# Batch softmax attention: the sums of units 3 and 9 of every sixteen go from VectorE to TensorE

**Trace summary.** The page is one execution under the profiler, slowest core; times in us unless marked ns, Lnnn a source line. Parts: engine busy times, 40 slices in busy tenths (PEclk is TensorE's granted clock), DMA queues, the critical chain, the costliest instruction groups (busy, mean ns, idle before and its releaser), DMA issues. The chain is left out here.

```text
span 2546.7 us, 52147 instructions; the slowest of 8 cores (2532.0 to 2546.7 us)
## 1 busy us (share of the span) xinstructions
PE 2117.3 (83%) x17798; PEld 1346.8 (53%) x17798; DVE 1898.4 (75%) x3434; ACT 1788.9 (70%) x3808; POOL 1339.0 (53%) x949
## 2 busy tenths in 40 slices
PE   5888999989898987677777777698899999999856
PEld 2444444444444443444444444366677777777633
DVE  4777777777777774599999999722777777777642
ACT  4888888888888973566667676533777778777613
POOL 5644554444554410588888888710654545544320
PEclk8999999999999998899999999888999999999967
DMA  7999999999999991301101010040233233232200
GB/s 202 312 317 291 293 293 297 298 290 300 293 298 293 297 306 48 54 2 18 27 11 33 4 24 2 10 130 1 75 94 93 56 99 96 59 97 57 60 1 5
DMA packets 205602, 352.43 MB, mean 138 GB/s; under 512 B 27766, under 2 KB 55292, under 8 KB 203580
## 3 DMA queue, kind: packets, MB, share of 16 engines
q1 hardware_dynamic: 198700, 337.96, 45.2%
q10 hardware_dynamic: 6640, 11.15, 1.4%
HBM read 161.84 MB, written 142.87 MB: 120 GB/s over the span
## 5 line engine op out<-in xcount | busy, mean ns | idle before, releaser
L667 POOL TENSOR_TENSOR l1a_prob<-l1a_ex,l1a_rec 128x1024 f32<-128x1024 f32 x256 | 514.7, 2011 | 86.8 <-ACT l1a_rec L624 85.9
L1158 DVE CUSTOM_DVE_ANT_0 l0a_ex<-l0a_ring_psum,l0a_rel 128x512 f32<-128x512 f32 x512 | 350.7, 686 | 199.9 <-PE l0a_ring_psum L974 157.7
L1118 ACT ACTIVATE l0a_pc<-l0a_pps_psum 128x640 f32<-128x640 f32 x512 | 355.1, 695 | 94.8 <-PE l0a_pps_psum L963 92.4
L1111 ACT ACTIVATE l0a_ex<-l0a_ex,l0a_ntop 128x512 f32<-128x512 f32 x512 | 366.7, 717 | 39.3 <-DVE l0a_ntop L1158 30.1
L616 ACT ACTIVATE l1a_ex<-l1a_s_psum 128x1024 f32<-128x1024 f32 x256 | 262.7, 1026 | 178.6 <-PE l1a_s_psum L531 178.3
L1165 DVE COPY l0a_et<-l0a_ring_psum 128x512 f32<-128x512 f32 x512 | 352.1, 688 | 5.8 <-PE l0a_ring_psum L981 3.2
L981 PE MATMUL l0a_ring_psum<-model_ident,l0a_ex 128*128 128x128 f32 x2048 | 314.1, 276 | 36.9 <-DVE l0a_ntop L1158 33.5
L884 POOL TENSOR_SCALAR l0a_own_k<-l0a_kk,l0a_marks 128x512 f16<-128x512 f16 x128 | 199.5, 1564 | 247.0 <-PE l0a_ring_psum L974 246.9
L581 DVE TENSOR_REDUCE l1a_top<-l1a_s_psum 128x128 bf16<-128x1024 f32 x256 | 310.1, 1212 | 8.1 <-PE l1a_s_psum L524 8.1
L588 DVE TENSOR_REDUCE l1a_total<-l1a_ex 128x128 f32<-128x1024 f32 x256 | 308.8, 1206 | 2.4 <-ACT l1a_ex L616 2.4
L981 PEld LDWEIGHTS l0a_ring_psum<-model_ident,l0a_ex 128*128 128x128 f32 x2048 | 236.1, 141 | 104.2 <-DVE l0a_ntop L1158 48.6
(11 more groups left out here) (369 smaller groups left out, 4326.9 us busy)
## 6 DMA issues: line engine op xcount, KB each, us to landing
scratch<-l0a_pc SPq DMA_DIRECT2D x512, 272.0 KB, 5.1
l0a_rel<-scratch SPq DMA_DIRECT2D x128, 1024.0 KB, 8.9
l2fw_swapped<-l2fw_raw SPq DMA_DIRECT2D x384, 64.0 KB, 2.0
l2f_vev<-model_xt SPq DMA_DIRECT2D x96, 64.0 KB, 2.0
l2fw_wqkv<-in_L_ffn_Wqkv ACTq DMA_DIRECT2D x3, 1536.0 KB, 8.1
l1fw_w<-in_L_ffn_w SPq DMA_DIRECT2D x16, 256.0 KB, 4.7
l2f_wqkv<-in_L_ffn_Wqkv ACTq DMA_DIRECT2D x2, 1536.0 KB, 9.0
l2f_vev<-model_xt SPq DMA_DIRECT2D x144, 16.0 KB, 1.8
```

The costliest lines, as they stand in the source:

```text
L667: nc.gpsimd.tensor_tensor(prob[n % PROBS][:].rearrange("p b q -> p q b"), ex[n % EXS][:], rec[n % EXS][:].rearrange("p (q b) -> p q b", b= ...
L1111: nc.scalar.activation(ex[g % EXS][t][:], ex[g % EXS][t][:], ACT.Exp, scale=-1.0, bias=ntop[:, g % 2, t:t + 1]).then_inc(ex_ready, 1)
L1118: nc.scalar.activation(pc[g % KEPT][:, t, :], p_ps[t % 2][:, first_col:first_col + WIN], ACT.Copy).then_inc(pc_ready, 1)
L1158: nc.vector.tensor_tensor_reduce(ex[g % EXS][t][:], ring[content_place(TB * g + t) % RING][:], rel[g % RINGS][:, t, :], 1.0, 3.0e38, ALU.a ...
```

**Old kernel.**

| what | value |
|---|---|
| median of 3 runs | 2552.28 us (2550.35 to 2560.53) |
| profiled execution, its own time | 2548.67 us |
| span of its slowest core (core 7) | 2546.7 us |
| spans of the 8 cores | 2532.0 to 2546.7 us |
| mean granted TensorE clock, core 7 | 0.953 |
| TensorE matmul busy in the span | 2117.3 us (83%) |
| VectorE busy | 1898.4 us (75%) |
| ScalarE busy | 1788.9 us (70%) |
| GpSimd busy | 1339.0 us (53%) |
| this attention on core 7 | begins at 1022.8 us, first unit before 1100 us, last one after 1600 us |

**Reference program.**

```python
Q, K, V = (heads of x @ w_q, x @ w_k, x @ w_v)      # 16 heads of 8 features, 8 batches, 512 rows
scores = jnp.einsum('bhqd,bhkd->bhqk', Q, K)
attn = jax.nn.softmax(scores / SCALE, axis=0)
vals = jnp.einsum('bhqk,bhkd->bhqd', attn, V)
```

**Change tried.** In each run of sixteen units, units 3 and 9 ("held") write their exponentials batch by batch into buffers of their own, and TensorE sums the eight batches with eight products by the identity, two of them in each of four consecutive turns of its loop, into an unused quarter of the other output tile. VectorE leaves out `total_of` for them. Their reciprocal, probabilities and value products come as the ninth and fifteenth of the run (places 8 and 14), so ScalarE takes no reciprocal in one turn of each run and two in the last. `VALUE_LAG` goes from 2 to 3.

```diff
-    SLOTS, EXS, PROBS, VALUE_LAG = 3, 4, 4, 2
+    SLOTS, EXS, PROBS, VALUE_LAG = 3, 4, 4, 3
...
+    HELD, SUM_AFTER, SUM_STEPS, FILL_AT = (3, 9), 2, 4, (9, 10, 15, 16)
+    ORDER = (0, 1, 2, 4, 5, 6, 7, 8, 3, 10, 11, 12, 13, 14, 9, 15)
+    TAKEN = (1, 1, 1, 0, 1, 1, 1, 1, 1, 1, 1, 1, 1, 1, 1, 2)
...
+    def taken_at(n):
+
+        first = n // RUN * RUN + sum(TAKEN[:n % RUN])
+        return range(first, first + TAKEN[n % RUN])
...
+        held_ex = [sb(f"held_ex{u}", [P, B, P]) for u in range(len(HELD))]
...
+        held_of = lambda n: held_ex[held_rank(n) % len(HELD)]
+        sum_of = lambda n: o_ps[(n // RUN + 1) % 2][:, 0, P:2 * P]
...
-                def values(n):
-                    g, q, c, k = place(n)
-                    run = n // RUN
-                    pe.wait_ge(prob_ready, n + 1)
+                def values(i):
+                    g, q, c, k = place(unit_of(i))
+                    run = i // RUN
+                    pe.wait_ge(prob_ready, i + 1)
                     if k == 0 and q == 0:
                         pe.wait_ge(v_filled, g * MEMBERS + c + 1)
-                    if n % RUN == 0 and run >= 2:
+                    if i % RUN == 0 and run >= 2:
                         pe.wait_ge(o_ready, run - 1)
                     for b in range(B):
                         j = b % HALF
                         last = nc.tensor.matmul(o_ps[run % 2][j * ROWS:(j + 1) * ROWS, b // HALF, 0:P], own_v[c][:, b * TB + k, :],
-                                                prob[n % PROBS][:, b, :], start=(n % RUN == 0 and b < HALF),
-                                                stop=(n % RUN == RUN - 1), skip_group_check=True)
+                                                prob[i % PROBS][:, b, :], start=(i % RUN == 0 and b < HALF),
+                                                stop=(i % RUN == RUN - 1), skip_group_check=True)
                     last.then_inc(pv_ready, 1)
+
+                def batch_sum(n, part):
+                    if part == 0:
+                        pe.wait_ge(ex_ready, n + 1)
+                        if n % RUN == HELD[0]:
+                            pe.wait_ge(o_ready, n // RUN)
+                        else:
+                            pe.wait_ge(ln_ready, index_of(n - n % RUN + HELD[0]) + 1)
+                    for b in range(part * B // SUM_STEPS, (part + 1) * B // SUM_STEPS):
+                        last = nc.tensor.matmul(sum_of(n), m.ident[:], held_ex[held_rank(n) % len(HELD)][:, b, :], start=(b == 0), stop=(b == B - 1),
+                                                skip_group_check=True)
+                    if part == SUM_STEPS - 1:
+                        last.then_inc(sum_ready, 1)
...
+                    for p in HELD:
+                        if 0 <= n < units and 0 <= n % RUN - p - SUM_AFTER < SUM_STEPS:
+                            batch_sum(n - n % RUN + p, n % RUN - p - SUM_AFTER)
                     if n >= VALUE_LAG:
-                        values(n - VALUE_LAG)
+                        for i in taken_at(n - VALUE_LAG):
+                            values(i)
...
                 def total_of(n):
+                    rank = plain_rank(n)
                     dve.wait_ge(ex_ready, n + 1)
-                    if n >= EXS:
-                        dve.wait_ge(rec_ready, n - EXS + 1)
-                    nc.vector.tensor_reduce(total[n % EXS][:], ex[n % EXS][:], AX.X,
+                    if rank >= EXS:
+                        dve.wait_ge(ln_ready, plain_index(rank - EXS) + 1)
+                    nc.vector.tensor_reduce(total[rank % EXS][:], ex[rank % EXS][:], AX.X,
                                             ALU.add).then_inc(total_ready, 1)
...
-                    total_of(n)
+                    if not held(n):
+                        total_of(n)
...
+                    if held(n) and held_rank(n) >= len(HELD):
+                        act.wait_ge(prob_ready, held_index(held_rank(n) - len(HELD)) + 1)
+                    elif not held(n) and plain_rank(n) >= EXS:
+                        act.wait_ge(prob_ready, plain_index(plain_rank(n) - EXS) + 1)
+                    if held(n):
+                        nc.scalar.activation(held_of(n)[:], s_ps[n % SLOTS][:], ACT.Exp, scale=inv_scale).then_inc(ex_ready, 1)
+                    else:
+                        nc.scalar.activation(ex[plain_rank(n) % EXS][:], s_ps[n % SLOTS][:].rearrange("p b q -> p q b"), ACT.Exp,
+                                             scale=inv_scale).then_inc(ex_ready, 1)
+
+                def recip(i):
+                    n = unit_of(i)
+                    if held(n):
+                        act.wait_ge(sum_ready, held_rank(n) + 1)
+                        nc.scalar.activation(lnt[i % EXS][:], sum_of(n), ACT.Ln).then_inc(ln_ready, 1)
+                    else:
+                        act.wait_ge(total_ready, plain_rank(n) + 1)
+                        nc.scalar.activation(lnt[i % EXS][:], total[plain_rank(n) % EXS][:], ACT.Ln).then_inc(ln_ready, 1)
+                    act.wait_ge(ln_ready, i + 1)
+                    if i >= EXS:
+                        act.wait_ge(prob_ready, i - EXS + 1)
+                    nc.scalar.activation(rec[i % EXS][:], lnt[i % EXS][:], ACT.Exp, scale=-1.0).then_inc(rec_ready, 1)
...
-                    recip(n)
+                    for i in taken_at(n):
+                        recip(i)
...
+                    for c, p in enumerate(FILL_AT):
+                        g, at = divmod(done - (TB - 1) * RUN, per_group)
+                        if 0 <= g < GROUPS - 1 and at == p:
+                            fill((g + 1) * MEMBERS + c)
...
-                for n in range(units):
-                    pool.wait_ge(rec_ready, n + 1)
-                    if n >= PROBS:
-                        pool.wait_ge(pv_ready, n - PROBS + 1)
-                    nc.gpsimd.tensor_tensor(prob[n % PROBS][:].rearrange("p b q -> p q b"), ex[n % EXS][:],
-                                            rec[n % EXS][:].rearrange("p (q b) -> p q b", b=1).broadcast_to([P, P, B]),
-                                            ALU.mult).then_inc(prob_ready, 1)
+                for i in range(units):
+                    pool.wait_ge(rec_ready, i + 1)
+                    if i >= PROBS:
+                        pool.wait_ge(pv_ready, i - PROBS + 1)
+                    n = unit_of(i)
+                    if held(n):
+                        nc.gpsimd.tensor_tensor(prob[i % PROBS][:], held_of(n)[:],
+                                                rec[i % EXS][:].rearrange("p (b q) -> p b q", b=1).broadcast_to([P, B, P]),
+                                                ALU.mult).then_inc(prob_ready, 1)
```

More of the change, by code:

```diff
@@ L428, in batch_softmax_attention, with unit_of, index_of, held @@
     units = H * TB * TB
+    HELD, SUM_AFTER, SUM_STEPS, FILL_AT = (3, 9), 2, 4, (9, 10, 15, 16)
+    ORDER = (0, 1, 2, 4, 5, 6, 7, 8, 3, 10, 11, 12, 13, 14, 9, 15)
+    TAKEN = (1, 1, 1, 0, 1, 1, 1, 1, 1, 1, 1, 1, 1, 1, 1, 2)
+    def unit_of(i):
+        return i // RUN * RUN + ORDER[i % RUN]
+    def index_of(n):
+        return n // RUN * RUN + ORDER.index(n % RUN)
+    def held(n):
+        return n % RUN in HELD
+    def plain_rank(n):
+        return n // RUN * (RUN - len(HELD)) + sum(p not in HELD for p in range(n % RUN))
+    def held_rank(n):
+        return n // RUN * len(HELD) + HELD.index(n % RUN)
+    def plain_index(rank):
+        per_run = RUN - len(HELD)
+        return index_of(rank // per_run * RUN + [p for p in range(RUN) if p not in HELD][rank % per_run])
+    def held_index(rank):
+        return index_of(rank // len(HELD) * RUN + HELD[rank % len(HELD)])
+    def taken_at(n):
+        first = n // RUN * RUN + sum(TAKEN[:n % RUN])
+        return range(first, first + TAKEN[n % RUN])
     with nc.cleanup_on_exit():
@@ L446, in batch_softmax_attention @@
         o_ps = [ps(f"o{u}", [P, 2, 2 * P]) for u in range(2)]
-        s_ready, top_ready, shifted, ex_ready, total_ready, ln_ready, rec_ready, prob_ready, pv_ready, v_filled, o_ready = (
-            sem(n) for n in ("s_ready", "top_ready", "shifted", "ex_ready", "total_ready", "ln_ready", "rec_ready", "prob_ready",
+        s_ready, top_ready, shifted, ex_ready, total_ready, sum_ready, ln_ready, rec_ready, prob_ready, pv_ready, v_filled, o_ready = (
+            sem(n) for n in ("s_ready", "top_ready", "shifted", "ex_ready", "total_ready", "sum_ready", "ln_ready", "rec_ready", "prob_ready",
                              "pv_ready", "v_filled", "o_ready"))
+        held_of = lambda n: held_ex[held_rank(n) % len(HELD)]
+        sum_of = lambda n: o_ps[(n // RUN + 1) % 2][:, 0, P:2 * P]
         fp_ps = [[s_ps[u][:, i * HALF:(i + 1) * HALF, :] for u in range(2)] for i in range(2)]
@@ L466, in last_of, with valued @@
             return g * per_group + (TB - 1) * RUN + c * TB + TB - 1
+        def valued(g, c):
+            run = (g * TB + TB - 1) * RUN
+            return max(index_of(run + c * TB + k) for k in range(TB)) + 1
```

(22 more changed lines are left out.)

**Predicted.** The prediction took VectorE, busy for all of the 100 us window, to bound the stage. Its terms, 12.5 gained less 1 for TensorE and 2 for the tail, gave 9.5 us less, about 2543 us; it forecast 2542 us, range 2522 to 2560.

**Effect.** The edit saved 0.59% of the run time.

| what | before | after |
|---|---|---|
| median of 22 runs each | 2558.72 us | 2542.15 us |
| ratio of after to before, 95% interval | | 0.9941 (0.9927 to 0.9956) |
| this attention, core 5: first maximum to output projection | 590.2 us | 580.1 us |
| its 256 units: first maximum to last maximum | 575.8 us | 563.4 us |
| its tail: last maximum to output projection | 14.4 us | 16.7 us |

What follows compares the result with a forecast made beforehand.

Steps and rivals of the forecast that it cites:

- The gain per dropped sum: On VectorE, 0.39 us for each held unit, 12.5 us in all, as the next sum waits for its exponential.
- 0.74 us of idle time: VectorE, free at 1302.64 without the held unit's sum, stands idle about 0.74 us before the next sum; nothing later recovers it.
- TensorE's identity products: Eight float32 products per held unit, two taking 0.63 us, fit TensorE's 0.63 us of idle time; 1 us taken off.
- four turns that are just full: TensorE's four turns after each held unit should cost little, as sums have 0.39 us of room; 1 us taken off.
- the feared 0.15 us a turn: Strongest way to slower: TensorE's weight switch makes 128 turns 0.15 us longer than VectorE's, adding 19 us, about 2562 us.
- it keeps up: GpSimd needs 2.01 us a unit and waits 0.24 us for the reciprocal, so it keeps up, also with the end-of-run pair.
- The tail: At the stage's end, the pair of late units and the longer lag add about 2 us once.
- The total: Whole kernel: 12.5 - 1 - 2 = 9.5 us less, about 2543 us; forecast 2542 us, range 2522 to 2560.
- its likeliest case: Whole kernel's time within 0.5% of before, chance 0.57; faster by over 0.5% had 0.30, slower by over 0.5% 0.13.

**Why the prediction was right, and where its size fell short.**

**The main cause.** The kernel became faster because VectorE, which paces this attention, leaves out 32 of 512 batch reductions; it gained only about a third of what they cost, because after each one it runs out of work until ScalarE has made the exponential of the next unit. The units took 563.4 us instead of 575.8: 12.4 us, or 0.39 us for each dropped reduction of 1.13 us. With the order of VectorE's work changed so that another maximum fills that gap, they took 544.6 us, which is 31.2 us of the possible 36.

**The gain per dropped sum: right.** The forecast was 0.39 us a held unit, because the next unit's chain of maximum, subtraction and exponential would take 3.00 us against three reductions (3.39 us). The trace shows 2.97 us for the chain, so a held unit gives 0.42 us, and VectorE stands idle for 0.63 us ahead of the next sum. The forecast's 0.74 us of idle time counts from the moment at which VectorE could start the next reduction, 0.08 us before it ends the last; so counted the trace has 0.71. With the sums dropped and nothing added the units gained 11.9 us. That the units' 12.4 us meet the forecast's 12.5 so closely is in part luck: 32 times 0.42 would be 13.4, and the first held unit of the stage gave nothing, since its wait was 1.06 us. The reading that made the forecast possible is that an engine that is 100% busy had less than half a microsecond of slack behind it here: removing work from it exposed the next-longest path at once.

**TensorE's identity products: 1 us was taken off, and they cost none.** With one product of constants in place of the eight for each held unit, the stage (this attention) took 579.9 us instead of 580.1, and TensorE's busy time fell by 48 us in 500. The forecast had four turns that are just full. They are nearly so: two products last 0.66 us by the trace (0.63 forecast), but overlap their neighbours, and bring TensorE from 1.63 to 2.13 us of a turn of 2.26. No row had a price for the feared 0.15 us a turn, and 19 us in all, and it did not come: with a sum of the old cost put back on VectorE and all of the added work kept, the units took 575.9 us against 575.8 before.

**GpSimd: right that it keeps up, wrong by what it needs.** The forecast used 2.01 us for every unit; a held unit's product takes 2.35 us, with its result written and the reciprocal repeated in another pattern. It stayed hidden, also at the faster beat of the kernel with the extra maximum first, where GpSimd is 95% busy.

**The tail: right, from a guess.** About 2 us were forecast for the pair of late units and the longer lag at the end, and worked out from no row. From the last maximum to the output projection it went from 14.4 to 16.7 us, 2.3 more, and to 16.7 or 16.8 in every kernel that had the late units; it stayed at 14.5 in the one that had not. How the 2.3 us divide between the pair and the lag is not shown.

**The total: the way and the range held, the size of the whole is not settled.** The forecast was 9.5 us less, and the stage itself is 10.1 us shorter. The terms behind it measured 12.4 us gained (12.5 forecast), nothing for TensorE (1 off) and 2.3 us for the tail (2 off), so their errors nearly cancel. That the forecast time of 2542 us is the measured median, 2542.15, is luck: it started from 2552.28 us, the median of three executions, where the kernel before has 2558.72 over 22.

By the ratio the whole kernel was faster by 15.1 us (11.3 to 18.7), or 0.59% (0.44 to 0.73%), so which side of the 0.5% of its likeliest case it falls on is not clear. If all of it is real, the step that missed is the last one, from the stage to the whole kernel: no trace here shows the remaining 5.0 us, of which 1.2 are outside the interval. How one averages matters about as much. Of the 22 executions before, the 14 between 2546.01 and 2569.47 us have a median of 2552.19, and the 16 of the changed kernel that the ratio keeps have 2541.55: 10.6 us apart, and 13.7 by the means. In two other sets of executions the kernel before alone had medians of 2558.9 and 2550.2 us. Against this, the whole kernel never came out behind its stage. It was 12.0 us faster against 10.3 with one product for eight, 28.9 against 28.9 with the extra maximum first, and 16.3 against 11.8 with the sums merely dropped; with a sum put back it was 21.5 us slower against 26.1 (addends apart) and 0.3 against 2.4 (side by side). Whether that is chance or a small effect outside the stage stays open.

The Trainium skill, in "VectorE: DVE Perf Modes", section "The perf-mode tier table", says that a reduction runs in the 1x mode, one element a cycle, whatever its type and memory. At the 0.96 GHz of its section "Specifications", 1024 elements would be an estimated 1.07 us; the trace has 1.13 us from start to start, from PSUM as from SBUF, so it agrees. The one case that it does not fit is the sum over addends 128 elements apart in SBUF, at 1.95 us: there the measurement decides.

**What to carry to other kernels.**

Before taking work from an engine that is 100% busy, follow the next unit's chain from the point where the work is dropped, and compare its length with what is left on the engine: where the chain is the longer one, as here, the gain is the old spacing less the chain (3.39 - 2.97 us), and not the duration of the dropped work (1.13 us). The gap that is left can be filled by order: another piece of ready work ahead of the one that waits gave 18.8 us here, more than the change itself. A partner engine with a gap of the right size took the moved work for nothing here, in pieces that fit, and its finishing late was paid once, at the end.

**What the runs showed of the hardware.**

The layout of the addends decided the time of a VectorE sum: over 128x1024 float32 in SBUF it took 1.21 us with the eight addends side by side and 1.95 us with them 128 elements apart, while a maximum over the same strides from PSUM took 1.21 us. No run separates the memory from the operation in that last pair. The Trainium skill, "SBUF — State Buffer", section "Door 1: The DMA port swizzle", has 16-byte lines in SBUF, and a penalty for each access that goes to a new line. The slower sum from SBUF agrees, as its addends are 512 bytes apart.

GpSimd's product went the other way: 2.36 us where the held exponentials are read packed and written packed with the reciprocal repeated over batches, against 2.02 us where the result is written at steps of 128 elements and the reciprocal is repeated eight times in a row. No run separates the read of the reciprocal from the write.
